# Last FFN of a four-layer kernel: tile loop written out, a tile deeper, 71 tiles, and its first layer as three short-format products

### Which function is being tuned?

```python
def _L1_ffn_ref(x, Wr, W1, W2):
    E, F, K = (8, 256, 2)
    flat = x.reshape(-1, Cc)                         # 4096 x 128
    logits = flat @ Wr.T
    weights, ids = jax.lax.top_k(logits, K)
    weights = jax.nn.softmax(weights, axis=-1)
    router_weights = jnp.zeros((N, E)).at[rows, ids].add(weights)
    h = jnp.einsum('nc,efc->nef', flat, W1)          # W1: 8 x 512 x 128
    val, gate = (h[..., :F], h[..., F:])
    act = val * jax.nn.silu(gate)
    expert_outputs = jnp.einsum('nef,ecf->nec', act, W2)
    return jnp.einsum('nec,ne->nc', expert_outputs, router_weights)
x = x + _L1_ffn_ref(_layernorm(x, axis=-1), ...)
```

### What was edited?

The first layer's product in F32 becomes three products in F32R on TensorE: low half of the input by high half of the weights, high by high, and high by low, summed in one PSUM bank. The high halves are written as F32R copies by ScalarE (`xdT` per tile; `w1h` once, in attention group 2), the low halves are the differences, by VectorE (`xdl` per tile; `w1d` in place, once, in the same group). The transpose of the next tile now waits for the subtraction too, since that reads bank 0. All tiles are written out on every engine; the input transpose goes four tiles ahead instead of three, the second product and its output follow one iteration later, an expert's number is loaded directly ahead of its first product, and `dest` has a column per tile. There are 71 tiles instead of 72. GpSimd's remaining scatters of the last attention group stand at every other tile instead of at every one, and its semaphore step ahead of each output scatter (`stands_alone`) goes.

```diff
-ND1 = NTOK * K1 // P + E1
-ND1 = (ND1 + 7) // 8 * 8
-LAP1 = 8
+ND1 = NTOK * K1 // P + E1 - 1
+ND1_PAD = ND1 + 1
 NQ1 = 4
...
 NRS = 3
-AMONG = 32
...
-        w1d = sb("w1d", [P, E1, 2 * F1])
+        w1d = sb("w1d", [P, E1, 2 * F1], F32R)
+        w1h = sb("w1h", [P, E1, 2 * F1], F32R)
...
-        dest = sb("dest", [P, LAP1], U32)
-        xdT = sb("xdT", [P, 2, P])
-        sg = sb("sg", [P, 2, F1])
-        ac = sb("ac", [P, 2, F1])
-        acT = sb("acT", [P, 2, F1])
+        dest = sb("dest", [P, ND1], U32)
+        xdT = sb("xdT", [P, 2, P], F32R)
+        xdl = sb("xdl", [P, 2, P], F32R)
+        sg, ac, acT = (R[:, 0, i * GT:(i + 1) * GT].rearrange("p j d -> p (j d)").rearrange("p (a n) -> p a n", a=2) for i in range(3))
...
+            for q in range(ND1 % NQ1):
+                tile_after(ND1 // NQ1 * NQ1 + q, q)
 
...
             for q in range(NQ1):
-                sp.wait_ge(s_put[q], put_from[q] + 16 * (ND1 // NQ1))
+                sp.wait_ge(s_put[q], put_from[q] + 16 * len(range(q, ND1, NQ1)))
...
-            def tile_out(t, q):
+            def tile_out(t):
                 pool.wait_ge(s_dest, t + 1)
                 pool.wait_ge(s_yd, t + 1)
-                stands_alone(pool)
                 pool.indirect_dma_start(
-                    out=rows1_out[:, :], out_offset=bass.IndirectOffsetOnAxis(ap=dest[:, q:q + 1], axis=0),
-                    in_=yd[:, q % NQ1, :], in_offset=None, bounds_check=NPLACE - 1, oob_is_err=False).then_inc(s_put[q % NQ1], 16)
+                    out=rows1_out[:, :], out_offset=bass.IndirectOffsetOnAxis(ap=dest[:, t:t + 1], axis=0),
+                    in_=yd[:, t % NQ1, :], in_offset=None, bounds_check=NPLACE - 1, oob_is_err=False).then_inc(s_put[t % NQ1], 16)
 
             power4(last)
-            for t in range(AMONG):
-                if 0 <= t - ROUTED < GT * K1:
-                    if t == ROUTED:
-                        pool.wait_ge(s_row1, NG)
-                        pool.wait_ge(s_place, NG)
-                    scatter_rows(last.par, (t - ROUTED) // K1, (t - ROUTED) % K1)
-                tile_out(t, t % LAP1)
-            with pool.Fori(AMONG // LAP1, ND1 // LAP1) as lap:
-                for q in range(LAP1):
-                    tile_out(lap * LAP1 + q, q)
+            for t in range(ND1):
+                if t == ROUTED:
+                    pool.wait_ge(s_row1, NG)
+                    pool.wait_ge(s_place, NG)
+                n, odd = divmod(t - ROUTED, 2)
+                if 0 <= n < GT * K1 and not odd:
+                    scatter_rows(last.par, n // K1, n % K1)
+                tile_out(t)
...
+
+            def weight_high(e):
+                def stage(grp):
+                    if isinstance(grp.g, int) and grp.g == 2:
+                        act.wait_ge(s_w2c, 96)
+                        act.activation(w1h[:, e], w1d[:, e].bitcast(F32), ACT.Copy).then_inc(s_w1h, 1)
+                return stage, NOW
...
-            def d_out(t, p, q, wait):
+            def d_out(t, p):
                 act.wait_ge(s_ydp, t + 1)
-                if wait is not None:
-                    act.wait_ge(s_put[q], put_from[q] + 16 * wait)
-                act.activation(yd[:, q], bank[6 + p][:, 0:P], ACT.Copy).then_inc(s_yd, 1)
+                if t >= NQ1:
+                    act.wait_ge(s_put[t % NQ1], put_from[t % NQ1] + 16 * (t // NQ1))
+                act.activation(yd[:, t % NQ1], bank[6 + p][:, 0:P], ACT.Copy).then_inc(s_yd, 1)
 
             among = {0: attended_in, 7: router_in}
-
-            def lap_of(lap, wait, left=ND1):
-                for q in range(NQ1):
-                    t, p = lap * NQ1 + q, q % 2
-                    if q + AHEAD < left:
-                        d_silu(t + AHEAD, p)
-                    if q + AHEAD + 1 < left:
-                        d_in(t + AHEAD + 1, 1 - p)
-                    if isinstance(t, int) and t in among:
-                        among[t](last)
-                    d_out(t, p, q, wait)
...
-            lap_of(0, None)
-            for lap in range(1, AMONG // NQ1):
-                lap_of(lap, lap)
-            with act.Fori(AMONG // NQ1, ND1 // NQ1 - 1) as lap:
-                lap_of(lap, lap)
-            lap_of(ND1 // NQ1 - 1, ND1 // NQ1 - 1, left=NQ1)
+            d_in(3, 1)
+            for t in range(ND1 + 1):
+                if t + AHEAD < ND1:
+                    d_silu(t + AHEAD, t % 2)
+                if t + AHEAD + 2 < ND1:
+                    d_in(t + AHEAD + 2, t % 2)
+                if t in among:
+                    among[t](last)
+                if t:
+                    d_out(t - 1, (t - 1) % 2)
...
+            def weight_low(e):
+                def stage(grp):
+                    if isinstance(grp.g, int) and grp.g == 2:
+                        dve.wait_ge(s_w1h, ended + e + 1)
+                        dve.tensor_tensor(w1d[:, e], w1d[:, e].bitcast(F32), w1h[:, e].bitcast(F32), ALU.subtract).then_inc(s_low, 1)
+                return stage, NOW
+
...
-            def d_dest(t, q, lap):
-                dve.wait_ge(s_xs[q % NQ1], 16 * (lap * (LAP1 // NQ1) + q // NQ1 + 1))
-                if q >= LAP1 or not isinstance(lap, int) or lap:
-
-                    dve.wait_ge(s_yd, t - LAP1 + NQ1 + 1)
-                dve.scalar_tensor_tensor(dest[:, q % LAP1:q % LAP1 + 1], xd[:, q % NQ1, P + 1:PX], tl[:, 0, bass.ds(t, 1)],
-                                         xd[:, q % NQ1, P:P + 1], ALU.not_equal, ALU.add).then_inc(s_dest, 1)
-
-            def lap_of(lap, left=ND1):
-                for q in range(LAP1):
-                    t = lap * LAP1 + q
-                    d_turn(t, q % 2)
-                    if q + AHEAD < left:
-                        d_act(t + AHEAD, q % 2)
-                    if q + AHEAD + 1 < left:
-                        d_dest(t + AHEAD + 1, q + AHEAD + 1, lap)
-                    if isinstance(t, int) and t in among:
-                        among[t](last)
+            def d_low(t, p):
+                dve.wait_ge(s_xsT, NPAIR + t + 1)
+                dve.tensor_tensor(xdl[:, p], bank[0][:, 0:P], xdT[:, p].bitcast(F32), ALU.subtract).then_inc(s_low, 1)
+
+            def d_dest(t):
+                dve.wait_ge(s_xs[t % NQ1], 16 * (t // NQ1 + 1))
+                dve.scalar_tensor_tensor(dest[:, t:t + 1], xd[:, t % NQ1, P + 1:PX], tl[:, 0, t:t + 1],
+                                         xd[:, t % NQ1, P:P + 1], ALU.not_equal, ALU.add).then_inc(s_dest, 1)
 
             among = {1: output_sums, 2: output_moments, 5: output_norm, 8: choose1, 9: count1, 10: place1, 11: tiles_left, 12: places_left,
                      13: late_list, 14: late_names}
+            d_low(0, 0)
+            d_low(1, 1)
             divide(last, ND // 2 - 1)
             for t in range(AHEAD + 1):
-                d_dest(t, t, 0)
+                d_dest(t)
             d_act(0, 0)
+            d_low(2, 0)
             d_act(1, 1)
-            for lap in range(AMONG // LAP1):
-                lap_of(lap)
-            with dve.Fori(AMONG // LAP1, ND1 // LAP1 - 1) as lap:
-                lap_of(lap)
-            lap_of(ND1 // LAP1 - 1, left=LAP1)
+            for t in range(ND1):
+                if t + AHEAD + 1 < ND1:
+                    d_low(t + AHEAD + 1, 1 - t % 2)
+                d_turn(t, t % 2)
+                if t + AHEAD + 1 < ND1:
+                    d_dest(t + AHEAD + 1)
+                if t + AHEAD < ND1:
+                    d_act(t + AHEAD, t % 2)
+                if t in among:
+                    among[t](last)
...
-            def d_in(t, q, lap):
-                pe.wait_ge(s_xs[q], 16 * (lap + 1))
-                pe.wait_ge(s_xsT, NPAIR + lap * NQ1 + q)
-                pe.transpose(bank[0][:, 0:P], xd[:, q, 0:P], ident).then_inc(s_xsTp, 1)
+            def d_in(t):
+                pe.wait_ge(s_xs[t % NQ1], 16 * (t // NQ1 + 1))
+                if t:
+                    pe.wait_ge(s_low, from_low + t)
+                else:
+                    pe.wait_ge(s_xsT, NPAIR)
+                pe.transpose(bank[0][:, 0:P], xd[:, t % NQ1, 0:P], ident).then_inc(s_xsTp, 1)
 
             def d_hidden(t, p, e):
-                pe.wait_ge(s_xsT, NPAIR + t + 1)
-                pe.matmul(bank[1 + p][:], xdT[:, p], w1d[:, bass.ds(e, 1), :].rearrange("p o n -> p (o n)"), start=True, stop=True
-                          ).then_inc(s_h, 1)
+                pe.wait_ge(s_low, from_low + t + 1)
+                high, low = (w[:, bass.ds(e, 1), :].rearrange("p o n -> p (o n)") for w in (w1h, w1d))
+                pe.matmul(bank[1 + p][:], xdl[:, p], high, start=True, stop=False)
+                pe.matmul(bank[1 + p][:], xdT[:, p], high, start=False, stop=False)
+                pe.matmul(bank[1 + p][:], xdT[:, p], low, start=False, stop=True).then_inc(s_h, 1)
...
-            def d_out(t, p, e, first):
+            def d_out(t, p, e):
                 pe.wait_ge(s_acT, t + 1)
-                if not first:
+                if t >= 2:
...
```

(72 more changed lines are left out.)

### Where does the old version spend its time?

How to read it: one execution, slowest core, us unless ns; L and a number is a source line. 1 busy time by engine, 2 the same in 40 slices (tenths; PEclk the granted TensorE clock), 3 DMA queues, 4 the chain that set the end, 5 groups by cost and what they waited for, 6 DMA issues and landing times.

```text
span 954.7 us, 20481 instructions
## 1 busy us (share of the span) xinstructions
PE 767.2 (80%) x6289; PEld 524.6 (55%) x6290; DVE 606.6 (64%) x2074; ACT 410.2 (43%) x990; POOL 367.5 (38%) x484
## 2 busy tenths in 40 slices
PE   5898888745989814798989999999998887898980
PEld 2565566532445402566767776676777654555550
DVE  4578777854555533667777877778776646444446
ACT  3366455431121223255545555555554443333434
POOL 2344443434223056720453545450303065544450
PEclk9899888866999956699999999999999999999995
DMA  9999000001999524558574757575553022222118
GB/s 206 311 394 394 17 12 12 12 23 33 340 339 342 178 62 139 122 156 253 173 174 139 193 142 194 141 191 140 156 151 108 26 63 62 70 62 61 53 45 264
DMA packets 117516, 142.09 MB, mean 149 GB/s; under 512 B 11154, under 2 KB 75800, under 8 KB 117174
## 3 DMA queue, kind: packets, MB, share of 16 engines
q1 hardware_dynamic: 107830, 123.60, 44.4%
q0 software_dynamic: 8448, 16.86, 6.1%
q10 hardware_dynamic: 1152, 0.52, 0.2%
HBM read 72.42 MB, written 44.89 MB: 123 GB/s over the span
## 4 chain that ended last, share of the span: by engine, by line
PE 55%; DVE 19%; issue 9%; ACT 8%; DMA 5%; POOL 3%; ACTq 0%; DVEq 0%; POOLq 0%; SPq 0%
PE banks L1989 7%; PE banks L1850 6%; PE bank L1764 4%; PE bank L2003 3%; DMA sb_S<-sb_mT 3%; PE bank L1891 3%; POOL sb_R L648 3%; DVE sb_mx L1311 3%; PE bank L1876 3%; PE bank L1632 2%; PE banks L1852 2%; DVE sb_hT L1177 2%; PE bank L1878 2%; ACT sb_gT L808 2%; PE bank L1877 2%
## 5 line engine op out<-in xcount | busy, mean ns | idle before, releaser
L1311 DVE TENSOR_REDUCE sb_mx<-banks 128x3 f32<-128x384 f32 x256 | 139.5, 556 | 79.6 <-PE banks L1852 75.8
L879 ACT ACTIVATE sb_PT<-bank 128x384 f32<-128x384 f32 x256 | 122.8, 490 | 132.4 <-PE bank L1878 130.1
L1850 PE MATMUL banks<-sb_S 120*128 120x256 f32 x512 | 129.5, 337 | 11.4 <-DMA sb_S<-parts 6.6
L1876 PE MATMUL bank<-sb_S 122*128 122x256 f32 x256 | 104.5, 408 | 13.2 <-DMA sb_S<-sb_mT 12.0
L648 POOL DMA_INDIRECT sb_R<-slots_out,sb_gidx x96 | 97.8, 1018 | 34.1 <-issue 26.8
L686 POOL DMA_INDIRECT rows_out<-sb_yd,sb_dest x72 | 70.1, 973 | 71.4 <-ACT sb_yd L928 36.9
L665 POOL DMA_INDIRECT rows_in<-sb_xg,sb_srow x64 | 63.3, 989 | 88.8 <-DVEq L1404 71.4
L1850 PEld LDWEIGHTS banks<-sb_S 120*128 120x128 f32 x512 | 83.3, 204 | 25.8 <-issue 13.0
L1989 PE MATMUL banks<-sb_w1d,sb_xdT 128*128 x144 | 80.9, 645 | 0.8 <-ACT sb_xdT L918 0.8
L1852 PE MATMUL banks<-sb_maskq,sb_identb 128*128 128x256 bf16 x256 | 75.6, 295 | 0.0
L1878 PE MATMUL bank<-sb_maskk,sb_identb 128*128 128x256 bf16 x256 | 74.2, 290 | 0.0
(11 more groups left out here) (324 smaller groups left out, 1717.3 us busy)
## 6 DMA issues: line engine op xcount, KB each, us to landing
sb_S<-sb_RR SPq DMA_DIRECT2D x60, 384.0 KB
rows_in<-sb_zrow SPq DMA_DIRECT2D x8, 2080.0 KB, 23.7
sb_w1r<-w SPq DMA_DIRECT2D x32, 512.0 KB, 6.1
sb_w2r<-w SPq DMA_DIRECT2D x32, 512.0 KB, 7.4
sb_S<-parts SPq DMA_DIRECT2D x128, 96.0 KB
parts<-sb_qkh SPq DMA_DIRECT2D x32, 256.0 KB
sb_xd<-rows_in SPq DMA_DIRECT2D x72, 65.0 KB, 1.8
parts<-sb_qkl SPq DMA_DIRECT2D x16, 256.0 KB
```

What stands on the lines that cost most here:

```text
L879: act.activation(PT[:, i % 2, n, :], bank[4 + n % 2][:, P:512], ACT.Exp, scale=SCORE_SCALE).then_inc(s_exp, 1)
L1311: dve.tensor_reduce(m[:, n // GB, n % GB], bank[n % GB][:].rearrange("p (c n) -> p c n", c=4)[:, 1:4, :], AX.X, ALU.max).then_inc(s_maxr, 1)
L1850: pe.matmul(bank[b][:, c * 2 * P:(c + 1) * 2 * P], SQ[0:KM, 2 * r + h, n0:n0 + P], keys, start=(c == 0), stop=False, skip_group_check=True)
L1876: pe.matmul(bk[:, 0:2 * P], k1, q, start=True, stop=False, skip_group_check=True)
```

### How fast was the old version?

| | before |
|---|---|
| median of 3 runs (lowest to highest) | 954.27 us (952.86 to 958.97) |
| the profiled execution: its own time | 956.57 us |
| the profiled execution: its span | 954.7 us |
| TensorE matmul busy in the span | 767.2 us (80%), 6289 instructions |
| VectorE, ScalarE, GpSimd busy | 606.6 us (64%), 410.2 us (43%), 367.5 us (38%) |
| chain that ended last, share by engine | PE 55%, VectorE 19%, issue 9%, ScalarE 8%, DMA 5%, GpSimd 3% |
| granted TensorE clock, mean | 0.912 |
| first and last first-layer matmul of the last FFN start at | 765.9 and 925.9 us |

### What happened to the run time?

New time over old: 0.9689, so faster.

| | before | after |
|---|---|---|
| median of the runs | 954.91 us (952.09 to 959.16, 10 runs) | 924.69 us (923.73 to 928.28, 10 runs) |
| span of the profiled execution | 954.7 us | 923.3 us |
| first and last first-layer matmul start at | 765.9 and 925.9 us | 763.4 and 893.6 us |
| TensorE matmul busy | 767.2 us | 748.0 us |
| VectorE, ScalarE, GpSimd busy | 606.6, 410.2, 367.5 us | 620.9, 413.8, 365.7 us |

The ratio is 0.9689 (95% interval 0.9667 to 0.9711), 30.2 us less: faster, as forecast, by half as much again as the 20 us that were predicted. The last FFN's tiles carry nearly all of it: from the first to the last first-layer matmul 130.2 us in place of 160.0, 29.8 less, of the 31.4 us between the two profiled spans.

What follows compares the result with a forecast made beforehand. The prediction took TensorE to bound most of the last FFN. Savings of 14 us (format), 9 (lap heads) and 1.7 (one tile less), about 25, less small added costs, gave 934 us, range 922 to 947.

Steps and rivals of the forecast that it cites:

- the largest term, 14 us for the format: Last FFN's first-layer product: three short passes replace four F32 ones, about 0.2 us less per tile, 71 tiles, 14 us.
- the lap heads: Start of each eight-tile lap, three expert loads in a row: 1.69 us in issue, at most 13.5 us back, 9 counted.
- where 2 were foretold: First tiles of the last FFN, where routing fills VectorE: the added subtraction costs perhaps 2 us.
- 1 us in all for the load directly ahead of its product: Last FFN on TensorE: the lone expert load ahead of its product costs 1 us, if the deeper order hides it.
- the way to slower: Last FFN: load exposed, 0.3 us per tile (21 us), and subtraction stretching a loop by 0.15 us: 961 us; slower 0.05.
- a steady tile of 1.86 us is TensorE's own work: Last FFN away from lap heads: TensorE bounds most of it, the chain repeating about every 1.86 us.
- splitting the weights into their two halves: Attention groups: eight 512-column operations each on ScalarE and VectorE cost 1 to 3 us.

### Why the time fell, and where the prediction was right and wrong

**Main cause.** The kernel went from 954.9 to 924.7 us (ratio 0.9689, 0.9667 to 0.9711) by the new order alone (all tiles written out, one load of an expert's number per tile, the input transpose four tiles ahead, the second product an iteration later, one tile less): with it and the old F32 product the kernel took 922.1 us (ratio 0.9654, 0.9617 to 0.9691). The three short products gave nothing measurable there, and in the old order they alone made the kernel slower, 968.5 us (ratio 1.0128, 1.0092 to 1.0165). From the 954.7 us of the kernel before in the runs of that comparison, the new order's 32.6 us divide as follows:

- TensorE's hardware loop written out, with the three expert loads kept in a row at each eighth tile (the head of a lap): 949.3 us, 5.4 less. TensorE's stop at a head went from 1.8 to 2.1 us down to 1.2 to 1.3.
- One load per tile, carried over, in place of three at each head: 937.8 us, 11.5 less. A load holds TensorE's queue 0.47 us (302 ns for the load, 151 and 18 for what follows it), three in a row 1.4 us; with them spread the stops are gone.
- The rest of the order: to 922.1 us, 15.7 less. Of that the fourth tile ahead accounts for 7.3: with it taken back alone the kernel took 929.4. Of the remaining 8.4 us one tile less is about 1.9 by a tile's period, and the traces show 6.4 in the first twenty tiles, which took 47.0 us in the old order with one load per tile and 40.6 in the new one with three tiles ahead. In them the second product's waits for VectorE's copy of `acT`, 5.7 us in seven, are gone. Whether its later place alone took them away, or the moved work of the last attention group and the other engines' loops helped, was not tried one by one.

**Predicted: the total.** 934 us in a range of 922 to 947; 924.7 came. The direction held, but that the time lies in the range is in part luck: the largest term, 14 us for the format, did not come, the lap heads gave more than their term, and the deeper order, which had no term at all, made up for it.

**Predicted: three short products are 0.2 us shorter than the F32 one, so 14 us over 71 tiles. This step failed.** The price of a product was right: 0.23 us each against the 0.21 to 0.24 foretold, and 0.86 for the F32 one, though three of them save 0.16 us and not 0.2. The Trainium skill, FP8 and Floating Point Precision, section TensorE Precision Notes, says that true FP32 takes four passes through the array; this case's trace agrees roughly, 0.86 us against 0.23. The step from a product's price to a tile's period failed. The changed kernel's tile took 1.65 to 1.68 us, with 1.48 of matmul in it; with F32 in the same order it took 1.64, with no gap. The shorter work met the queue: with 70 of the 71 loads of an expert's number left out, so that all rows go through one expert, a tile of the short-format kernel took 1.48 us. And the subtraction made TensorE wait 5.6 us for VectorE in the first tiles, where 2 were foretold; in the profiled executions the first twenty tiles took 46.4 us with it and 40.5 with the F32 product, and up to about 1.9 us of that can be a lower granted clock (0.94 against 1.00 from 769 to 800 us).

**Predicted: 1 us in all for the load directly ahead of its product.** Too small: in the short-format kernel it is about 0.18 us per tile (1.66 less 1.48), 9 us over the 50 steady tiles, more than the 0.16 us that the format takes off a tile's work. The prediction named this mechanism, with 0.3 us a tile, as part of the way to slower. Taking the load away brings back only 5.5 us (919.2), as then SyncE's row loads, one per 1.5 us, bound the tiles.

**Predicted: the lap heads, where three experts' numbers were loaded in a row, give back 9 us.** Too small: with TensorE's stream written out and one load per tile the kernel gained 17. Spreading the loads gave 11.5 of it; the other 5.4 are the hardware loop's own price, which was not in the sum. The Trainium skill, Runtime: NRT & Kernel Launch, section Instruction fetch mechanics, says that a taken branch whose target lies outside the two pages held forces a fetch before execution goes on, and names this as one reason why kernels prefer full unrolling; the 5.4 us of the written-out loop agree in direction, but no run here separates a fetch from the loop's other instructions.

**Predicted: a steady tile of 1.86 us is TensorE's own work.** Missed: of the 1.85 us only 1.64 are. In the old order the copy of the transposed input stands on ScalarE behind the silu of the product before, so each product waits for the one before it: product to its end 1.12 us, 0.04 to the silu, 0.28 from its start to the copy's, copy 0.27, 0.14 to the next, in sum 1.85. The chain of the kernel before shows this as PE's own time, about 0.95 us for the first product in place of 0.86 and 0.57 for the second in place of 0.45. So the deeper order, which the prediction gave no term, was worth 0.21 us in each steady tile. With three tiles ahead put back into the new order the tile went from 1.64 to 1.85 us; with the copy put ahead of the silu in the old order the first product lost its wait, but the second product took one up and the tile stayed at 1.78. The same loop explains the slower kernel with short products in the old order: the subtraction, 0.29 us, joins it, and a steady tile took 2.01 us. The prediction had such a stretch, of 0.15 us, among its ways to slower; it came in the old order, with 0.16 us, and not in the new one.

**Predicted: splitting the weights into their two halves costs 1 to 3 us in the attention groups.** Not seen: the FFN's first product starts at 763.4 us after and 765.9 before, and over the runs at 761 to 768 with and without the split.

### What carries over to other kernels?

Before an engine's work is made shorter, add up its pieces at their shortest in the same trace (0.86 + 0.11 + 0.45 + 0.22 = 1.64 us here) and compare the sum with the period (1.85 us): the difference is a wait here, though the chain calls it PE, and it has to go first. Look for it where an operation starts a constant 0.14 us after another engine's ends, tile after tile. A register load in a matmul stream is work of the queue: spread it, and count it again once the matmuls around it are cut.

### What did the runs show of the hardware?

- A load of one number to a register takes 302 ns on TensorE's queue and 269 ns on SyncE's (medians), and with the instructions behind it 0.47 us on TensorE's. It was hidden where a tile held 1.64 us of F32 matmuls and showed by about 0.18 us where it held 1.48 us of shorter, more numerous ones. The Trainium skill, DMA: Bandwidth & Descriptors, section Latency and other measured facts, gives a floor of about 600 ns for `tensor_load`, the name of the operation in these traces; they show half of that, and the measurement decides.
- A product of 512 columns took 0.23 us of TensorE in F32R and 0.86 us in F32, both at a granted clock of 1.00 (the 2.4 GHz level): with three for one TensorE's work in a tile goes from 1.64 to 1.48 us, 0.16 less.
- A copy or subtraction on another engine reached the product that waited for it 0.14 us after its end (copy to 907.03, product from 907.17 us in the kernel before; subtraction to 896.73, product from 896.87 us with the short products in the old order).
